# A graph-attention and mixture-of-experts layer: products one tile later in the nodes stage, and a GpSimd drain in the experts loop

**Profile.** How to read it: one execution, slowest core, us unless ns; L and a number is a source line. 1 busy time by engine, 2 the same in 40 slices (tenths; PEclk the granted TensorE clock), 3 DMA queues, 4 the chain that set the end, 5 groups by cost and what they waited for, 6 DMA issues and landing times. The chain is left out here.

```text
span 2573.4 us, 79883 instructions
## 1 busy us (share of the span) xinstructions
PE 2041.1 (79%) x23367; PEld 1662.5 (65%) x23368; DVE 1555.2 (60%) x4748; ACT 1174.8 (46%) x4615; POOL 1471.6 (57%) x1414
## 2 busy tenths in 40 slices
PE   1887677777777777777777746672999999999997
PEld 0554565655565556555655534461999999999997
DVE  4443688888888888888888856571333333333332
ACT  0554455555555555555555526670333333333332
POOL 2332777777777777777777710563444444444443
PEclk9999899999999999999999978875999999999999
DMA  7676999999999999999999987953322222222221
GB/s 238 219 256 227 283 297 300 299 300 299 300 299 299 300 299 301 300 299 299 299 299 300 300 203 163 195 130 125 69 38 39 36 36 38 38 38 37 36 38 27
DMA packets 489448, 507.96 MB, mean 197 GB/s; under 512 B 135640, under 2 KB 407769, under 8 KB 489207
## 3 DMA queue, kind: packets, MB, share of 16 engines
q0 software_dynamic: 102208, 286.18, 37.6%
q1 hardware_dynamic: 364150, 197.57, 27.6%
q10 hardware_dynamic: 22976, 23.07, 3.0%
HBM read 406.00 MB, written 100.60 MB: 197 GB/s over the span
## 5 line engine op out<-in xcount | busy, mean ns | idle before, releaser
L655 POOL DMA_INDIRECT g_we<-kvtab,g_idx x980 | 937.4, 957 | 315.4 <-issue 297.0
L1550 ACT ACTIVATE experts_hT<-experts_ph,experts_gb 128x128 f32<-128x128 f32 x840 | 239.2, 369 | 504.4 <-PE experts_ph L1575 504.4
L1464 POOL DMA_INDIRECT out<-experts_y,experts_to x105 | 250.0, 2381 | 373.3 <-DVE experts_y L1510 355.1
L1575 PE MATMUL experts_ph<-experts_xT,experts_w1t 128*128 128x128 f32 x3360 | 395.4, 276 | 0.0
L725 ACT ACTIVATE edges_prT<-edges_ppT 128x512 f32<-128x512 f32 x245 | 146.3, 597 | 540.0 <-PE edges_ppT L804 540.0
L1575 PEld LDWEIGHTS experts_ph<-experts_xT,experts_w1t 128*128 128x128 f32 x3360 | 386.8, 193 | 0.1
L1586 PE MATMUL experts_py<-g_we,experts_hT 128*128 x1680 | 380.2, 379 | 1.0 <-issue 0.8
L733 ACT ACTIVATE edges_pr<-edges_psc,edges_nm 128x128 f32<-128x128 f32 x980 | 346.2, 365 | 8.7 <-DVE edges_nm L678 8.6
L769 PE MATMUL edges_prel<-edges_oh,g_relp 64*128 64x256 bf16 x1470 | 124.3, 274 | 284.0 <-DVE edges_oh L669 279.5
L1586 PEld LDWEIGHTS experts_py<-g_we,experts_hT 128*128 128x128 f32 x1680 | 311.2, 190 | 39.5 <-issue 1.6
L705 DVE TENSOR_TENSOR edges_kT<-edges_pk,edges_rt 128x512 f32<-128x512 f32 x490 | 316.1, 686 | 25.1 <-PE edges_pk L782 9.9
(11 more groups left out here) (189 smaller groups left out, 2784.1 us busy)
## 6 DMA issues: line engine op xcount, KB each, us to landing
edges_q<-qtab SPq DMA_DIRECT2D x980, 64.0 KB
acctab<-edges_acc SPq DMA_DIRECT2D x245, 130.0 KB
g_we<-W ACTq DMA_DIRECT2D x16, 1024.0 KB, 14.3
edges_dt<-dts SPq DMA_DIRECT2D x245, 64.0 KB
g_we<-kvtab,g_idx POOLq DMA_INDIRECT x980
xx<-nodes_xo SPq DMA_DIRECT2D x49, 256.0 KB, 2.2
kvtab<-nodes_kv SPq DMA_DIRECT2D x49, 256.0 KB, 2.6
qtab<-nodes_qo SPq DMA_DIRECT2D x49, 256.0 KB, 2.8
```

Of the source, the lines that this page charges most:

```text
L655: pool.indirect_dma_start(out=kv[n % 8][:, i, :], out_offset=None, in_=a["kvtab"], in_offset=bass.IndirectOffsetOnAxis(ap=g.idx[:, 4 * n + ...
L1464: pool.indirect_dma_start(out=a["out"], out_offset=bass.IndirectOffsetOnAxis(ap=to[t.slot][:, 0:1], axis=0), in_=y[t.slot][:], in_offset=N ...
L1550: last = act.activation(hT[b][:, m, :], ph[b][j][:, m % 4, :], ACT.Gelu, bias=gb[t.slot % 4][:, 2 * KD + m:2 * KD + m + 1])
L1575: last = nc.tensor.matmul(ph[b][j][:, m % 4, :], w1t[b][:, c * H + m * P:c * H + (m + 1) * P], xT[b][:, c, :], start=(c == 0), stop=(c == ...
```

**Timings so far.**

| what | value |
|---|---|
| time, median of 3 runs | 2575.85 us (2575.02 to 2577.55) |
| time of the profiled execution | 2575.26 us |
| its span | 2573.4 us |
| transposes of the nodes stage (L548), first and last start | 65.3 and 241.9 us |
| edges stage, first work seen | about 256 us |
| output rows of the experts stage (L1464), first and last start | 1811.1 and 2561.6 us |
| nodes stage, 140 to 180 us: busy of 40 us | PE 34.24, ACT 22.46, DVE 16.49, POOL 15.47 |
| DMA share in that stretch | 0.76 |
| experts stage, 1900 to 2500 us: busy of 600 us | PE 598.01, POOL 281.85, DVE 228.82, ACT 195.06 |

**Reference program.**

```python
def _L0_gnn_ref(node_features, edge_index, edge_relations, query_emb, Wq, bq, Wk, bk, Wv, bv, rel_w, Wo, bo, gamma, beta):
    enh = node_features + 0.1 * query_emb[None, :]
    Q = (enh @ Wq + bq).reshape(N, H, D)
    K = (enh @ Wk + bk).reshape(N, H, D)
    V = (enh @ Wv + bv).reshape(N, H, D)
    ...                       # edge attention over 100000 edges, softmax per destination
    out = msgs.reshape(N, H * D) @ Wo + bo
    x = out + node_features
    ...                       # layernorm

def _L0_ffn_ref(x, Wr, br, ln_g, ln_b, W1, b1, W2, b2):
    ...                       # router: the two best of 8 experts for each token
    h = jax.nn.gelu(jnp.einsum('end,edh->enh', xe, W1) + b1[:, None, :], approximate=False)
    y = jnp.einsum('enh,ehd->end', h, W2) + b2[:, None, :]
    ...
    out = (weights[:, :, None] * sel).sum(axis=1)

x = x + _L0_gnn_ref(_layernorm(x, axis=-1), edge_index, edge_type_64, ...)
x = x + _L0_ffn_ref(_layernorm(x, axis=-1)[None], ...)[0]
```

**Change tried.** In the nodes stage, TensorE does the products of tile t-3 in body t where it did those of tile t-2; the transposes stay at t-1. All that comes behind the products moves with them: ScalarE's query copy and VectorE's `keep` from t-3 to t-4, and SyncE's whole `store`, which holds the stores of `xo`, `kv` and `qo`, from t-3 to t-4. GpSimd's `keep`, SyncE's load and the number of buffers (four) stay as they are. In the experts stage GpSimd has a `drain` at the end of each body of the loop.

```diff
             def both(t):
                 load(t + 3)
-                store(t - 3)
+                store(t - 4)
             sp.wait_ge(q_clear, 4)
-            walk(sp, -3, NT + 2, both, head=3, tail=6)
+            walk(sp, -3, NT + 3, both, head=3, tail=7)
...
                 mv_of(t)
-                keep(t - 3)
-            walk(v, 0, NT + 2, body, head=2, tail=3)
+                keep(t - 4)
+            walk(v, 0, NT + 3, body, head=2, tail=4)
...
             def body(t):
-                q_of(t - 3)
+                q_of(t - 4)
                 sd_of(t)
                 xT_of(t - 1)
             act.wait_ge(q_clear, 4)
-            walk(act, 0, NT + 2, body, head=2, tail=3)
+            walk(act, 0, NT + 3, body, head=2, tail=4)
...
             def body(t):
-                products(t - 2)
+                products(t - 3)
                 turn_x(t - 1)
-            walk(pe, 1, NT + 1, body, head=2, tail=2)
+            walk(pe, 1, NT + 2, body, head=2, tail=3)
...
             def body(t):
                 gather(t + 4)
                 add(t)
+                pool.drain()
             walk(pool, 0, MT - 5, body, period=YS)
```

**Predicted.** It took GpSimd's loop through load, xo store and landing to bound the nodes stage, 4.4 us a tile against 3.60. 2575.9 + 34 (loop) - 4 (last three tiles), drain 0, gave 2606 us, range 2592 to 2618.

**Outcome.** Change in run time: +0.93%.

| what | before | after |
|---|---|---|
| time, median (range) | 2575.43 us (2572.27 to 2577.55) | 2599.49 us (2598.35 to 2601.05) |
| ratio, 95% interval | | 1.0093 [1.008, 1.0105] |
| span of the profiled execution | 2573.4 us | 2598.2 us |
| first gather of the edges stage (the nodes stage is over) | 256.7 us | 287.4 us |
| first expert result `experts_y` | 1805.6 us | 1836.1 us |

The account below looks back on a forecast made before the run.

Parts of the forecast that it names:

- a loop that takes 4.4 us a tile: Nodes stage: GpSimd's additions, load issue, xo store issue and landing follow one another each tile, 4.4 us against 3.60.
- the way from landing to GpSimd's start: Nodes stage, part of the 4.4 us: waking GpSimd after the xo store lands takes about 0.05 us, an estimate.
- The loop costs 34 us over 42 tiles: Nodes stage: the loop binds from tile 4 to tile 45, 42 times 0.8 us, 34 us more.
- the last three tiles give back 4: End of the nodes stage: later bodies have no load to wait for, tiles run closer together, about 4 us less.
- A drain has room in the experts stage and costs 0 us: Experts stage: GpSimd idles 3.41 us a tile before its scatter and gathers four tiles ahead, so 0 us.
- The rival: Nodes stage: xo store lands before GpSimd asks, 0.47 us a tile saved, 2553 us; chance of faster 0.08.

**Why the prediction was right, and where it was not.**

The prediction was 2606 us, slower, and 2599.49 us was measured. **The main cause of the slowdown is the `xo` store that moved one place back in SyncE's order.** The store now stands behind the load that waits for GpSimd's tile n-1, and GpSimd's tile n waits for the store to land, so each tile of the nodes stage costs GpSimd, load, store and landing in a row: 4.52 us in place of 3.60. With that store put back alone and the rest of the change kept the kernel took 2533.39 us; with that store moved alone and the products left where they were it took 2607.05 us, against 2577.14 us of the kernel before in the same series.

Point by point:

- *GpSimd's two additions, the load's issue, the store's issue and its landing form a loop that takes 4.4 us a tile.* Right. The trace has 0.19 us from GpSimd's end to the load's issue, 0.55 to the store's, 2.38 until GpSimd starts again and 1.40 for its additions, 4.52 in all. The term that was short is the way from landing to GpSimd's start: the prediction put 0.05 us, a figure for which it had no row, and the traces give about 0.18, as 2.38 less the median landing of 2.2. The Trainium skill ("Perfetto Trace Analysis", section "DMA Instruction — HWDGE (DVE, Sync)") says that the record of such an issue ends before the data has moved and that a write to HBM can delay the semaphore long. The trace agrees with the first: the issue of the store takes 0.33 us and its landing 2.2. That writing to HBM is what makes it long, no run here shows.
- *The loop costs 34 us over 42 tiles, and the last three tiles give back 4.* The net was right (30 predicted, 30.7 measured to the first edges gather), but in part by luck, as its errors cancel. By the starts of GpSimd's first addition, the 41 steps from tile 4 to tile 45 took 185.6 us (76.03 to 261.60) against 148.4, 37.2 more. The last three steps gave back 3.4 (7.2 us against 10.6). And the stage's beginning gave back 3.1, a term that the prediction did not have: GpSimd's tile 4 starts at 76.03 us and not at 79.17.
- *A drain has room in the experts stage and costs 0 us.* This is the step that failed. That it has room was right: it holds GpSimd for about 3.0 us of the 3.41 that it idled. The loop from first to last result took 754.8 to 755.6 us in three kernels with a drain in each tile and 754.0 to 754.7 in three without any, so it costs 1.6 us at most. But the drain also shortens the end of the program, from 11.8 to 5.1 us after the start of the last scatter, which the prediction had not looked at. Without the drain the changed kernel took 2606.4 us; the drain alone took the kernel before from 2577.14 to 2571.03 us, and a single drain after the loop had the same effect (2570.09 against 2575.25 us). The prediction was 6.5 us too high, and the 6.7 us less at the end account for it. That the two agree so closely is partly chance: executions of one kernel differ by some us, and the traces have 0.7 us more than forecast up to the first edges gather and 0.9 more in the experts loop.
- *The rival: the loop does not close and TensorE saves 0.47 us a tile, 2553 us.* It did not happen, and its price was too small. With the loop opened (the `xo` store put back) a tile fell from 3.60 to 2.82 us, 0.78 less. The 0.47 us were the idle time of one tile; between 100 and 225 us of the kernel before the mean is 0.53 (18.6 us before 35 tiles). The rest was hidden in work shown as busy. With the waits gone, the K/V products of the next tile begin 0.22 us after its transposes, and not only when the transposes end as shown (0.38 us long), and the four K/V products are shown as 1.88 us and not as 1.98. Before the change TensorE is shown busy 34.24 of 40 us, 86%, but the same work back to back fills 2.82 of 3.60, 78%. The Trainium skill ("Perfetto Trace Analysis", section "Tensor Engine Instruction (MATMUL, LD_WEIGHTS)") says that the end of a matmul in a trace is an estimate and that weight loads can be pulled ahead. The trace agrees: with the `xo` store put back, the products begin at 145.79 us and their first weight load at 145.69, while the transposes are shown from 145.57 for 0.38.

**What to carry to other kernels.**

When a consumer in a pipeline is made to lag one more tile, list what moves with it. A store that only frees a buffer should not lag because the data next to it does: ask for each buffer which engine waits for the store's landing, and what stands before the store in its queue. Before this change the same chain of addition, load, store and landing ran over two tiles, about 4.5 us for two (an estimate from the 4.52 measured after it), well under the 3.60 us that each tile took, so nothing waited for it. Shortened to one tile, it sets the pace. And the idle time shown before an engine's instruction need not be the whole gain of removing its wait: here it was 0.53 us a tile on the mean, and the gain was 0.78.

**What the runs showed of the hardware.**

A drain on GpSimd after a scatter by indirect DMA is not free: about 3.0 us in each tile, against 0.3 us from one such instruction to the next without it. It is not lost either: this program without a drain took 11.8 us from the start of the last scatter to its end, with the DMA engines silent in the last 8 of them, and 5.1 us when a drain had been made earlier, be it in each of the tiles or once (about 7.8 us long) before the last four scatters. That one drain, put where GpSimd idles near the end, gained 5 us, ratio 0.9977 [0.9967, 0.9987]. The last 8 us of the kernel before, from 2565.4 to 2573.4:

```profile
DMA packets 0, 0.00 MB, mean 0 GB/s; under 512 B 0, under 2 KB 0, under 8 KB 0
```

What the program waits for in them, no run shows.

In the nodes stage the core's DMA engines could be 0.99 busy at 326 GB/s, with the median landing of the `xo` store (256 KB) grown only from 2.2 to 3.0 us, and TensorE still worked without a gap.
